# Two-layer cross-attention block on eight cores: three of its four attentions computed in another form, with a new step list

### What does this kernel compute?

```python
# layer 0: 16 heads of 8; layer 1: 16 heads of 64
x = x + mha(ln(x), ln(x))      # "sa0": 256 queries, 256 keys
x = x + mha(ln(x), context)    # "ca0": 256 queries, 64 keys
x = x + gelu(ln(x) @ w1.T + b1) @ w2.T + b2                       # "ff0"
x = attn(ln(x), ln(x)) + x     # "sa1"
x = attn(ln(x), context) + x   # "ca1"
x = (a * gelu(gate)) @ Wf + bf + x, with a, gate = split(ln(x) @ Wp + bp)   # "ff1"
# attention: p = softmax(q k^T * hd**-0.5); o = p v; o @ wo + bo
```

### What was edited?

All four steps of sa0's scores now use dense queries (`qd`, 128 rows for 16 heads of 8) and keys `km` of which a copy for each of four positions in a 32-row group has the other three heads' rows zeroed. All scores of sa0 and ca0 are plain float32, in four row groups of 32 at a time. The maximum is added to the scores by key in PSUM by a float32r product with the identity (`a0`, `a2`). Cross-attention 0 makes its exponentials by key, without transposes of them (`b2`, `c2`, `a2`). Self-attention 1 transposes the weights ahead (`wt`), makes q and k of each head (`q1`, `k1`), scores by query (`b1`), exponentials and their sums by query on ScalarE, divides on VectorE (`nr1`), transposes the probabilities (`t1`) and multiplies with the values as weights (`pv1`), so that the output comes out transposed. All eight banks are in the ring until ff0, banks are dealt by the step that frees them, the residual's bias is added in the `up` step on VectorE, wa is loaded in three pieces, the bias of the dense queries and keys in eight small loads from ScalarE's queue, and the list of steps is new. Removed lines that stand in the kernel above are shown as "..." here.

```diff
-RING = 7
+RING = 8
 ACT_ROWS = (0,)
+DVE_WT = (1, 3)
+DVE_K1 = (1, 3)
+DVE_T1 = ()
 WARM = 9
 R = 32
-V0C, V1C = HD0 + 1, HD1 + 1
+V0C = HD0 + 1
...
 ORDER = """
-sa0: ln ln nm nm pre: hot sa0: T T k0 q0 q0 kr k0 pre: hot sa0: q0 b0 kr v0 v0 b0 b0 k0 b0 pre: ck0 sa0: kr pre: cv1
-sa0: m0 b0 q0 k0 c0 b0 kr pre: hot sa0: c0 m0 b0 m0 c0 b0 pv0 c0 o0 c0 m0 c0 pv0 c0 c0 o0 pv0 pv0 o0 o0 oT ca0: ln
-sa0: oT ca0: ln pre: hot sa0: wo0 wo0 ca0: nm nm pre: ck1 ca0: T up T up q0c q0c s1 s1 s1 s1 pre: qk ca0: pT s1 s1 pT pT
-s1 pT pT s1 pT pvc0 pT pT o0 pvc0 pre: vw ca0: oT o0 ff0: ln ln ca0: oT ff0: nm ca0: wo0 wo0 pre: g1 ff0: up nm T T w1
-up w1 sa1: ln ff0: w1 w1 w2 sa1: ln nm nm pre: qk sa1: T up T split split pre: hot sa1: t1 t1 b1 t1 v1 v1 b1 b1 up v1 t1
-mc v1 b1 c1 c1 c1 mc c1 pv1 c1 c1 c1 pv1 o1 c1 pv1 pv1 o1 ca1: ln pre: hot sa1: o1 wo1 o1 wo1 ca1: nm sa1: wo1 wo1
-pre: hot hot hot ca1: up T s1 s1 s1 nr s1 pT pvc1 nr nr nr pT pT pT ff1: ln ca1: pvc1 pvc1 pvc1 ff1: nm up pre: hot
-ff1: T pre: hot ff1: wp wp wp wp w2
+pre: hot sa0: ln ln nm nm T T pre: hot sa0: k0 q0 km v0 km km b0 c0 v0 a0 a0 a0 a0 b0 pv0 b0 c0 a0 a0 a0 a0 o0 c0 a0
+a0 a0 a0 b0 pv0 c0 a0 a0 a0 a0 o0 pv0 pv0 o0 pre: hot sa0: o0 ca0: ln pre: ck0 sa0: oT pre: hot sa0: oT ca0: ln nm
+sa0: wo0 wo0 pre: ck1 ca0: nm T pre: wt ca0: T q0c q0c up b2 pre: cv1 ca0: c2 a2 a2 a2 a2 pvc0 pvc0 o0 o0 pre: hot
+ca0: up pre: wt ff0: ln ln ca0: oT pre: hot ca0: oT wo0 ff0: nm ca0: wo0 pre: vw ff0: nm T pre: hot ff0: T w1 w1 w1 up
+up sa1: ln ff0: w1 w2 sa1: ln nm nm pre: g1 wt sa1: T pre: wt sa1: T q1 v1 k1 k1 b1 b1 up k1 q1 v1 nr1 v1 k1 t1 nr1 b1
+pv1 b1 t1 v1 wo1 nr1 t1 nr1 pv1 t1 pv1 pv1 wo1 ca1: ln nm up sa1: wo1 wo1 ca1: T s1 s1 s1 nr s1 nr pre: hot hot ca1:
+nr pT pre: hot ca1: pvc1 pT pre: hot ca1: pT pT nr pvc1 ff1: ln ca1: pvc1 pvc1 pre: hot hot ff1: nm T pre: hot hot
+ff1: up wp wp wp wp w2
...
+        wqd, wkd = sb("wqd", [P, P]), sb("wkd", [P, P])
+        bqk, mask4, bkm = sb("bqk", [P, 2]), sb("mask4", [P, 4]), sb("bkm", [P, 4])
+        qd, km = sb("qd", [P, TOK]), sb("km", [P, 4, TOK])
+        mx0 = sb("mx0", [P, QT, H], F32R)
         v32 = sb("v32", [P, QT, H, R])
         sums0 = sb("sums0", [P, NT0, TOK])
         rden0 = sb("rden0", [P, 2, H])
         on0, onT0 = sb("on0", [P, QT, H, HD0]), sb("onT0", [P, TOK])
 
...
+        kc, kx = sb("kc", [P, KEYS]), sb("kx", [P, 4, KEYS])
+        qc = sb("qc", [P, TOK])
+        mx2, mx2w = sb("mx2", [P, QT, H]), sb("mx2w", [P, QT, H, KEYS], F32R)
...
                 elif kind == "b0":
...
+                    if i == 0:
+                        pe.wait_ge(*taken(("q0", ph, 0)))
+                        pe.wait_ge(km_first, 1)
+                    else:
+                        pe.wait_ge(*((km_set, i) if i < 3 else taken(("k0", ph, 0))))
+                    four = [free(step, g) for g in range(4)]
+                    for t in range(QT):
+                        for g, (ps, full) in enumerate(four):
+                            ins = pe.matmul(ps[:, t * TOK:(t + 1) * TOK], qd[group(g), tile(t)], km[group(g), i, :], start=True, stop=True,
+                                            tile_position=(R * g, 0))
+                            if t == QT - 1:
                                 ins.then_inc(full, 1)
...
                 elif kind == "c0":
...
+                    if i > 0:
+                        pe.wait_ge(*((km_set, i) if i < 3 else taken(("k0", ph, 0))))
+                    four = [free(step, g) for g in range(4)]
+                    for t in range(QT):
+                        for g, (ps, full) in enumerate(four):
+                            pe.matmul(ps[:, t * TOK:(t + 1) * TOK], km[group(g), i, tile(t)], qd[group(g), :], start=t == 0, stop=False,
+                                      tile_position=(R * g, 0), skip_group_check=True)
+                elif kind == "a0":
+                    n, g = divmod(i, 4)
+                    pe.wait_ge(identr_set, 1)
+                    pe.wait_ge(*taken(("b0", ph, n), g))
+                    s, _ = banks.use[("c0", ph, n), g]
+                    by_tile = bank[s][:].rearrange("p (k t q) -> p k t q", k=QT, t=QT)
+                    for t in range(QT):
+                        ins = pe.matmul(by_tile[:, :, t, :], mx0[:, t, 4 * g + n:4 * g + n + 1].broadcast_to([P, P]),
+                                        identr[:].unsqueeze(1).broadcast_to([P, QT, P]), start=False, stop=t == QT - 1, skip_group_check=True)
+                    ins.then_inc(bank_full[s], 1)
                 elif kind == "pv0":
...
                     if i == 0:
                         pe.wait_ge(*taken(("v0", ph, QT - 1)))
+                    pe.wait_ge(*taken(("c0", ph, i), 3))
                     ps, full = free(step)
                     for k in range(QT):
                         for g in range(4):
...
+                            slot = slot_of["a0", ph, 4 * i + g, 0]
+                            ins = pe.matmul(ps[R * g:R * g + R, 0:TOK], v32[:, k, 4 * g + i, :], probs[:, slot, k * TOK:(k + 1) * TOK],
                                             start=k == 0, stop=k == QT - 1, tile_position=(0, R * g))
                     ins.then_inc(full, 1)
...
+                elif kind == "b2":
+                    pe.wait_ge(kx_set, 1)
+                    four = [free(step, g) for g in range(4)]
+                    for t in range(QT):
+                        pe.wait_ge(*taken(("q0c", ph, t)))
+                        for g, (ps, full) in enumerate(four):
+                            ins = pe.matmul(ps[:, t * TOK:(t + 1) * TOK], qc[group(g), tile(t)], kx[group(g)].rearrange("p j k -> p (j k)"),
+                                            start=True, stop=True, tile_position=(R * g, 0))
+                            if t == QT - 1:
+                                ins.then_inc(full, 1)
+                elif kind == "c2":
+                    four = [free(step, g) for g in range(4)]
+                    for p in range(2):
+                        for g, (ps, full) in enumerate(four):
+                            pe.matmul(ps[:, p * TOK:(p + 1) * TOK], kx[group(g), 2 * p:2 * p + 2, :].rearrange("p j k -> p (j k)"), qc[group(g), :],
+                                      start=p == 0, stop=False, tile_position=(R * g, 0), skip_group_check=True)
+                elif kind == "a2":
+                    pe.wait_ge(mx2w_set, i + 1)
+                    s, _ = banks.use[("c2", ph, 0), i]
+                    for p in range(2):
+                        for t in range(QT):
+                            n = 4 * i + 2 * p
+                            ins = pe.matmul(bank[s][:, p * TOK + t * P:p * TOK + (t + 1) * P], mx2w[:, t, n:n + 2, :].rearrange("p j k -> p (j k)"), identr[:],
+                                            start=False, stop=p == 1 and t == QT - 1, skip_group_check=True)
+                    ins.then_inc(bank_full[s], 1)
...
+                elif kind == "q1":
+                    pe.wait_ge(*taken(("T", ph, 0)))
+                    pe.wait_ge(*taken(("wt", "pre", i)))
+                    ps, full = free(step)
+                    for n in range(4):
+                        pair = 4 * i + n
+                        ins = pe.matmul(ps[:, tile(n)], wq1t[:, pair, :], h[:, 0:P], start=True, stop=True)
+                    ins.then_inc(full, 1)
+                elif kind == "k1":
+                    pe.wait_ge(*taken(("T", ph, QT - 1)))
+                    pe.wait_ge(*taken(("wt", "pre", 2 + i // 2)))
+                    ps, full = free(step)
+                    for n in range(2):
+                        pair = 2 * i + n
+                        ins = pe.matmul(ps[:, n * TOK:(n + 1) * TOK], wk1t[:, pair, :], h[:], start=True, stop=True)
+                    ins.then_inc(full, 1)
+                elif kind == "v1":
+                    t, half = divmod(i, 2)
+                    pe.wait_ge(*taken(("T", ph, t)))
+                    pe.wait_ge(wc_loaded, 16)
+                    ps, full = free(step)
+                    pe.matmul(ps[:], h[:, tile(t)], w("wv1", half * BANK, (half + 1) * BANK), start=True, stop=True).then_inc(full, 1)
+                elif kind == "b1":
+                    pe.wait_ge(*taken(("q1", ph, i // 2)))
+                    pe.wait_ge(*taken(("k1", ph, i)))
                     two = [free(step, g) for g in range(2)]
...
+                    for n in range(2):
                         for g, (ps, full) in enumerate(two):
...
                             r = slice(64 * g, 64 * g + 64)
...
+                            ins = pe.matmul(ps[:, n * TOK:(n + 1) * TOK], q1[r, 2 * i + n, :], k1[r, 2 * i + n, :], start=True, stop=True,
+                                            tile_position=(64 * g, 0))
+                            if n == 1:
                                 ins.then_inc(full, 1)
                 elif kind == "t1":
...
                     for k in range(2):
+                        pe.wait_ge(nr1_step, nr_n.at(("nr1", ph, i)))
```

(119 more changed lines are left out.)

520 lines of the change are left out of this document (196 added, 324 removed).

### What does the profiler show before the change?

How to read it: one execution, slowest core, us unless ns; L and a number is a source line. 1 busy time by engine, 2 the same in 40 slices (tenths; PEclk the granted TensorE clock), 3 DMA queues, 4 the chain that set the end, 5 groups by cost and what they waited for, 6 DMA issues and landing times.

```text
span 121.9 us, 1963 instructions; the slowest of 8 cores (111.5 to 121.9 us)
## 1 busy us (share of the span) xinstructions
PE 104.7 (86%) x687; PEld 82.9 (68%) x687; DVE 59.0 (48%) x166; ACT 56.6 (46%) x127; POOL 22.4 (18%) x38
## 2 busy tenths in 40 slices
PE   5959859999999797987798969999999976688592
PEld 4637649675644395854696959988999965378491
DVE  5744950659111257984163288980102324761341
ACT  4009241583767116497676635566343210655040
POOL 8504000697000032000042040000000011230300
PEclk9999975555555899999999999999999997786959
DMA  4899999940000000000000000000000000000000
GB/s 62 150 271 320 347 339 320 325 192 0 0 0 0 0 5 3 0 0 5 0 0 0 0 0 5 0 0 0 5 0 0 0 0 0 0 3 0 0 5 22
DMA packets 1769, 7.25 MB, mean 59 GB/s; under 512 B 384, under 2 KB 992, under 8 KB 1376
## 3 DMA queue, kind: packets, MB, share of 16 engines
q1 hardware_dynamic: 1760, 7.12, 19.5%
HBM read 7.06 MB, written 0.07 MB: 58 GB/s over the span
## 4 chain that ended last, share of the span: by engine, by line
PE 61%; DVE 12%; DMA 10%; POOL 4%; issue 4%; ACT 3%; SPq 3%; DVEq 0%
DMA kv<-kv_in 10%; PE bank L310 8%; PE bank L392 6%; PE bank L571 6%; PE bank L379 4%; POOL rstd L895 3%; PE bank L444 3%; PE bank L536 3%; DVE neg L849 3%; PE bank L610 3%; PE bank L515 2%; DVE mxq L845 2%; PE bank L581 2%; PE bank L369 2%; DVE z L797 2%
## 5 line engine op out<-in xcount | busy, mean ns | idle before, releaser
L895 POOL TENSOR_TENSOR rstd<-ve,minus_half 128x1 f32<-128x1 f32 x10 | 5.5, 549 | 66.5 <-DVE ve L782 66.3
L651 ACT ACTIVATE probs<-bank 128x512 f32<-128x512 f32 x24 | 13.4, 597 | 8.3 <-PE bank L562 5.1
L765 DVE RECIPROCAL rden<-bank 128x8 f32<-128x8 f32 (+2 forms) x10 | 2.1, 208 | 24.7 <-PE bank L410 12.5
L809 DVE TENSOR_REDUCE mx<-bank 128x2 fp32r<-128x512 f32 x16 | 10.0, 685 | 1.1 <-PE bank L358 1.1
L778 DVE BATCH_NORM_STATS2 stats<-bank 128x6 f32<-128x128 f32 x8 | 2.4, 296 | 12.0 <-PE bank L515 4.1
L571 PEld LDWEIGHTS bank<-v,probs 128*128 128x128 f32 x64 | 7.6, 192 | 0.3
L571 PE MATMUL bank<-v,probs 128*128 128x65 f32 x64 | 7.5, 272 | 0.0
L392 PE MATMUL bank<-probs,v 128*32 128x256 f32 x64 | 7.3, 621 | 0.0
L329 PE MATMUL bank<-vec,z 128*128 128x128 f32 x10 | 3.1, 318 | 4.8 <-DVE z L797 4.7
L668 ACT ACTIVATE v<-neg 128x256 f32<-128x256 f32 x11 | 4.5, 421 | 4.0 <-DVE neg L849 4.0
L335 PE MATMUL bank<-h,wa 128*128 128x256 f32 x16 | 5.5, 462 | 0.9 <-DMA wa<-wa_in 0.8
(11 more groups left out here) (155 smaller groups left out, 249.9 us busy)
## 6 DMA issues: line engine op xcount, KB each, us to landing
wd<-wd_in SPq DMA_DIRECT2D x1, 1792.0 KB, 21.7
kv<-kv_in SPq DMA_DIRECT2D x1, 1536.0 KB, 12.3
wc<-wc_in SPq DMA_DIRECT2D x1, 1536.0 KB, 17.1
wb<-wb_in SPq DMA_DIRECT2D x1, 704.0 KB, 8.4
wa<-wa_in SPq DMA_DIRECT2D x1, 576.0 KB, 6.3
rows<-rows_in SPq DMA_DIRECT2D x1, 384.0 KB, 6.5
x<-x_in SPq DMA_DIRECT2D x1, 128.0 KB, 2.6
kv<-kv_in SPq DMA_DIRECT2D x1, 96.0 KB, 5.6
```

What stands on the lines that cost most here:

```text
L651: act.activation(probs[:, slot_of[(*step, k)], :], ps[:], ACT.Exp, scale=SCALE0 if ph == "sa0" else SCALE1).then_inc(done, 1)
L809: dve.tensor_reduce(mx0[:, :, n, 32 * (2 * half + g) + 3 * HD0], ps[:].rearrange("p (q k) -> p q k", q=QT), AX_X, ALU.max, negate=True).th ...
L895: pool.tensor_tensor(rstd[:, i:i + 1], ve[:, i:i + 1], minus_half[:], ALU.pow).then_inc(rstd_set, 1)
```

### How fast was the old version?

| what | before |
|---|---|
| median of 3 runs | 123.53 us (123.47 to 124.23) |
| span of the profiled execution, slowest core (core 6) | 121.9 us |
| spans of the eight cores | 111.5 to 121.9 us |
| mean granted TensorE clock, core 1 (shortest span) | 0.969 |
| mean granted TensorE clock, core 6 (longest span) | 0.860 |
| PE busy, core 6 | 104.7 us (86%) |
| DVE, ACT, POOL busy, core 6 | 59.0, 56.6, 22.4 us |
| start of the first layer-norm statistics on the chain, core 6 | ca0 43.53, ff0 61.68, sa1 69.22, ca1 99.08, ff1 112.10 us |

### What was predicted before the run?

PE was taken to bound the kernel where the change acts, through its half clock in self-attention 0. Terms: 123.5 - 8 - 4 - 2 - 1 = 108.5 us, between 102 and 117.

### Faster or slower?

The kernel now needs 10.3% less time.

| | before | after |
|---|---|---|
| median of 6 runs | 123.78 us (122.77 to 124.23) | 112.06 us (110.11 to 114.21) |
| ratio after/before, 95% interval | | 0.8968 (0.8866 to 0.9071) |
| time of the profiled execution, span of its slowest core (core 6 in both) | span 121.9 us | 110.11 us, span 108.1 us |
| spans of the eight cores | 111.5 to 121.9 us | 103.5 to 108.1 us |
| PE, DVE, ACT, POOL busy, core 6 | 104.7, 59.0, 56.6, 22.4 us | 90.0, 52.6, 53.3, 13.8 us |

What follows compares the result with a forecast made beforehand.

Steps and rivals of the forecast that it cites:

- The half clock bounds self-attention 0: Self-attention 0: PE bounds it through its clock, 0.50 over 20 to 40 us on core 6; new products should restore full clock.
- Self-attention 0 gives 8 us: Self-attention 0: with eight wide projections, correction and m0 products removed, the stage ends near 34 instead of 42 us.
- PE's work: Self-attention 0: score and value steps 11 us, a0 products 5, projections and transposes 2; 18 us at full clock, 36 at half.
- Cross-attention 0 gives 4 us: Cross-attention 0: eleven max, shift, exp, transpose, copy chains become four banks of maximum, spread, exp; 18 us become about 14.
- Self-attention 1 gives 2 us: Self-attention 1: full-depth c1 products and old pv1 go; PE needs 24 us against 27, and a tail is added; gain 2 us.
- The tail that was feared: Self-attention 1: the chain exp, divide, transpose, copy adds a tail to PE's 24 us; no separate size given.
- The last two stages give 1 us: Cross-attention 1 and the last feed-forward: gain 1 us from the bias hop.
- The way to end slower: Clock stays half through self-attention 0 (products 36 us), ACT and DVE chain stalls self-attention 1: 127 us; chance 0.07 for slower by over 1%.

### Why was the prediction right in time and direction, and which of its terms were not?

**The outcome and its cause.** The kernel went from 123.78 to 112.06 us because each of the three attentions got cheaper in its new form, less what a new set of small loads cost. With the small loads replaced by two more columns of an existing load, the kernel took 103.46 us; putting one old form back into that kernel gave 108.81 us (self-attention 0), 107.86 us (cross-attention 0) and 109.33 us (self-attention 1, with the gap it left filled by blank products, which are products of zeros that only keep PE busy). So the forms are worth 5.3, 4.4 and 5.9 us, 15.6 together, and the loads took back about 8.6 us. Each old form was put into the new list of steps, which was not made for it: the old self-attention 1 took 30.7 us there and 29.9 us in the kernel before. These were separate swaps; that they add up was not tried. The difference between 119.1 us (103.46 and the three) and the kernel before on that chip, 122.65 us, was not split further. In it are the late load of the second cross-attention's weights, the bias of the residual and the clock in the last stages.

**Luck in the total.** The prediction was 108.5 us, 15 us less than before. On the slowest core of the profiled executions the stages gave 4.0 (forecast 8), 3.2 (4), 3.5 (2) and 3.0 us (1): the shortfall in the first was in part made up by the last two. And the forecast was for a kernel whose small loads cost nothing; that kernel takes 103.46 us, 5 us under it.

**The half clock bounds self-attention 0: right.** The prediction took from the trace that the slowest core ran 20 to 40 us at 0.50 with PE busy throughout, and that the new products would bring the clock back. After the change all eight cores lost the clock between 8 and 11 us, while PE waited for loads, and all were at 1.00 again from 20 us to the end of the stage. With the old form put back into the changed kernel, without the small loads and with no wait in this stage for the late load of the second cross-attention's weights, all eight fell to 0.50 in the stage, for 10 to 17 us. Moving the step that waits for this load in the kernel before changed the median by only 0.9 us of 122.65 (ratio 0.9835, 0.9719 to 0.9951), with the clock still lost for some 17 us on five cores. The form matters, then, and mostly by the clock: one core of that last run was at 0.50 for only 3 us and ended the old self-attention 0 at 33.5 us, where the new form ended at 31.7 us at best. The prediction's reason, that pairs of 32-row products leave half of the array unused, was argued and not measured apart: the old form also waits more often for VectorE and has other products between.

**Self-attention 0 gives 8 us: the step that missed.** It gave 4.0 us on the slowest core, and in that is a step of 3.7 us (values of the second cross-attention) which the new list moves to the next stage. Two terms were mis-sized. The first is the start. The prediction gave the new bias loads no cost at all, though the change puts eight of them on ScalarE's queue and makes VectorE wait for all eight before it copies the dense key weights. Seven of them took 0.64 us each to issue and the first 1.24 us, the last landed at 12.55 us, PE stood still from 6.8 to 13.2 us and the clock fell on all cores. Without these loads the first key product began at 7.70 instead of 13.25 us and the stage ended at 31.7 to 34.4 us instead of 36.0 to 39.5 us. The Trainium skill, DMA: Bandwidth & Descriptors, section Rules for kernel authors, advises to merge many small transfers into a large one and says that an access with a strided last dimension becomes one descriptor for each element. The trace agrees: 288 packets for 256 values (1 KB) on that queue, and 8.6 us gained by merging. The second is PE's work, forecast at 18 us at full clock: without the small loads, on a core at 1.00 throughout, PE was busy for 22.1 of the stage's 24.0 us. The eight score steps took 9.2 us and the four value steps 4.3 us, together 13.5 against 11, since a step takes 1.07 to 1.15 us and not half of the 1.86 us it takes at half clock; the added maxima took 4.9 us against 5, and all the rest 3.7 us against 2. That the stage without the loads ended near the forecast 34 us is therefore not a proof of the sum: the prediction never led from 18 us of work to this end.

**Cross-attention 0 gives 4 us: near.** The stage went from 18.15 to 14.93 us on the slowest core although it took over the values of the second cross-attention (1.9 us), and putting the old form back cost 4.4 us.

**Self-attention 1 gives 2 us: right in kind, too small.** The stage went from 29.86 to 26.32 us. PE stayed the bound (25.9 of 26 us busy), and the estimates of its products were near: 4.0, 3.9, 4.3 and 4.2 us for k1, v1, b1 and pv1 against 4 each, 4.3 us for the transposes against 4. Its total was 2 us higher than forecast both before (28.9 against 27) and after (25.9 against 24), so the difference of 3 us held. The tail that was feared from exponential, division, transpose and copy, for which the prediction took 1 us off, hardly showed, as PE had other steps to run meanwhile; ScalarE's 18.7 us and VectorE's 15.1 us lay beneath PE's work.

**The last two stages give 1 us: too small.** They took 19.8 instead of 22.8 us on the slowest core, but 18.8 to 20.1 against 19.0 to 22.8 us over all cores. The fastest cores gained almost nothing. The slowest core was at half clock at 102 to 105, 109 to 112 and 116 to 118 us before and is so only at 91 to 94 us now, so most of the 3 us is probably that. Which step of the new list does this was not tried.

**The way to end slower did not come.** It needed the clock at half through self-attention 0 and a stalled self-attention 1. The clock was at half for 3 to 10 us at the start of the one, and the other did not stall.

### What carries over to other kernels?

Look first at what a rewrite newly waits for at the start: eight loads of 0.1 KB cost more here than any one of the three attentions gained. Compare stages on several cores: here the stage whose end differed by 8.8 us from core to core (36.1 to 44.9 us) was the one that ran at half clock on most of them, and the one equal on all (29.8 to 29.9 us) got shorter by about as much as PE had less to do (3.5 and 3.0 us). When steps are moved, look at the gap they leave: three steps of blank products took 4.6 us off a kernel of 113.9 us.

### What did the runs show of the hardware?

- A clock once lost can stay at 0.50 although PE is busy all the time: 10.00 of 10.00 us in 20 to 30 us with the old self-attention 0, and all of 36 to 48 us on one core in the new cross-attention 0, with its weight transposes taken out. The Trainium skill, TensorE: Matmul & The Clock Gate, section What's actually happening, says that activity releases the throttle. Busy time as the trace counts it was not enough for that here; with the four-way products of the new self-attention 0 the clock was back by 20 us on every core that had lost it before.
- The clock is a matter of the single core and execution. In one execution, the first stage of the kernel before ended at 36.1 us on one core and at 44.9 us on another, with the same program.
- Small loads slowed the issuing of others. With eight small loads from ScalarE's queue (0.64 us each but for a first of 1.24 us, until 5.98 us), SyncE's issues took 0.42 and 0.45 us at first and 0.62 to 0.64 us from 3.5 to 7.5 us; without them the same issues took 0.43 to 0.46 us.
- Eight float32 products of 32 rows by 256 columns, two in each of the four row groups, took 1.08 us together at clock 1.00 and 2.09 us at 0.50.
